# Attention of a transformer layer: router logits by quarters of the row, two row buffers, and another order of the letters of a unit

## The diff under test

Three things are changed in the attention stage. The logits were 16 products (four row tiles, four quarters of the 512 numbers, 128 weights columns against 8 moving columns). Now four products, one for each quarter k of the 512 numbers, have the router's weights (8 columns, filled with zeros to 32) as weights and 512 rows as moving columns; each writes its own 32 partitions of one bank. VectorE copies that bank to SBUF, and a new letter N multiplies it with a constant `fold` that adds the four quarters and turns the result back to rows in partitions. The row buffer SR is doubled, so the next chunk's rows load while the one before is still sent; of the eight sends, four stay in the fourth unit and four go to the first unit of the chunk after. The strings of letters are another order with the same counts of A, B, V and D, and values stand four letters late instead of three. Where SR[:, t, :] stood elsewhere in the stage, SR[:, c % 2, t, :] stands now.

```diff
-    BASE = ["VABBABAB", "AVABAABBAB", "AVABABBAB", "VABBBAABA", "DABBABAAB", "ABBAVVBAB", "BAABBABV", "VAABABBAB",
-            "VABAABBAB", "VVAABABBAB", "VAABBABABAV", "DABABBAAB", "ADABBAABB", "ABADABABAB", "ABBABABAVVVM", "BABBAABAD"]
-    EXTRA = {0: {11: "O", 13: "O", 15: "O"}, 1: {1: "O", 10: "R", 11: "R", 12: "R", 13: "R"}, 2: {0: "L", 8: "K"}, 3: {}}
+    BASE = ["BBABAB", "ABABABVABA", "ABAVABABAB", "ABABAVVBABA", "BABADABBA", "ABBABABVV", "BABABABA", "BABBABVVV",
+            "BBABAB", "ABAVVABABBAA", "BABBAB", "VDAABBAABBVAA", "BADAABBB", "AADABABBAB", "BBAABABAVVVAMA", "BBBAABADA"]
+    EXTRA = {0: {11: "O", 13: "O", 15: "O"}, 1: {1: "O", 10: "R", 11: "R", 12: "R", 13: "R"}, 2: {0: "L", 1: "N", 8: "K"}, 3: {}}
     ORDER = [[BASE[kt] + EXTRA[g].get(kt, "") for kt in range(KT)] for g in range(KV)]
-    TURN, V_LATE, D_LATE = 13, 3, 1
+    TURN, V_LATE, D_LATE = 13, 4, 1
 
...
-    SENDS = {(3, 0): (0,), (3, 1): (1,), (3, 2): (2,), (3, 4): (3,), (3, 5): (4,), (3, 6): (5,), (3, 7): (6,), (3, 9): (7,)}
+    SENDS = {(3, 1): 0, (3, 3): 1, (3, 5): 2, (3, 7): 3}
+    LATE_SENDS = {(0, 1): 4, (0, 3): 5, (0, 5): 6, (0, 7): 7}
...
-        gw = s.sb("gw", [P, DK, E])
+        gw = s.sb("gw", [P, DK, 32])
+        fold = s.sb("fold", [P, E])
...
-        SR = s.sb("SR", [P, TT, D])
+        SR = s.sb("SR", [P, 2, TT, D])
...
-            def load_y(c, first):
-
-                if first:
+            def load_y(c):
+
+                if c == 0:
                     sp.wait_ge(zero_st, 16 * NZ)
-                else:
-                    sp.wait_ge(sent, 16 * 2 * TT * c)
+                elif c >= 2:
+                    sp.wait_ge(sent, 16 * 2 * TT * (c - 1))
                     gate(sp)
-                    sp.wait_ge(src_st, 16 * c)
+                    sp.wait_ge(src_st, 16 * (c - 1))
                 gate(sp)
-                sp.dma_start(SR[:], y_d[bass.ds(c, 1)].rearrange("a (t p) d -> p (a t) d", p=P)).then_inc(y_in, 16)
...
+            nc.gpsimd.tensor_tensor(fold[:], ident[:, 0:E], ident[:, 32:32 + E], ALU.add).then_inc(fold_made, 1)
+            for k in range(2, DK):
+                pool.wait_ge(fold_made, k - 1)
+                nc.gpsimd.tensor_tensor(fold[:], fold[:], ident[:, 32 * k:32 * k + E], ALU.add).then_inc(fold_made, 1)
...
-                if 0 in ns:
-                    pool.wait_ge(placed, PLACED * (c + 1))
-                    gate(pool)
+                pool.wait_ge(placed, PLACED * (c + 1))
+                gate(pool)
                 for n in ns:
                     k, t = n // TT, n % TT
                     nc.gpsimd.indirect_dma_start(
                         out=xe_d, out_offset=bass.IndirectOffsetOnAxis(ap=places[:, 0, k, t:t + 1].bitcast(U32), axis=0),
-                        in_=SR[:, t, :], in_offset=None, bounds_check=E * CAP - 1, oob_is_err=False).then_inc(sent, 16)
+                        in_=SR[:, c % 2, t, :], in_offset=None, bounds_check=E * CAP - 1, oob_is_err=False).then_inc(sent, 16)
...
-                            send(c - 1, SENDS[g, n])
+                            send(c - 1, (SENDS[g, n],))
+                        if (g, n) in LATE_SENDS and c > 1:
+                            send(c - 2, (LATE_SENDS[g, n],))
 
...
+            send(NC - 2, sorted(LATE_SENDS.values()))
...
+            def quarters_out(c, at):
+                count, bank = at
+                dve.wait_ge(a_mm, count + 1)
+                nc.vector.tensor_copy(sq[:], ps_a[:, bank, :]).then_inc(a_read, 1)
...
                             elif what == "L":
+                                quarters_out(c - 1, at)
+                            elif what == "N":
                                 choose(c - 1, at)
...
             def logits(c, at, rows_read):
                 bank = take(at)
                 pe.wait_ge(a_read, rows_read)
-                for t in range(TT):
-                    for k in range(DK):
-                        last = nc.tensor.matmul(ps_a[:, bank, t * E:(t + 1) * E], srT[:, t, k, :], gw[:, k, :], start=(k == 0), stop=(k == DK - 1))
+                for k in range(DK):
+                    last = nc.tensor.matmul(ps_a[32 * k:32 * (k + 1), bank, :], gw[:, k, :], srT[:, :, k, :], start=True, stop=True)
+                last.then_inc(a_mm, 1)
+
+            def logits_summed(c, at, quarters_read):
+                bank = take(at)
+                pe.wait_ge(a_read, quarters_read)
+                for t in range(TT):
+                    last = nc.tensor.matmul(ps_a[:, bank, t * E:(t + 1) * E], sq[:, t * P:(t + 1) * P], fold[:], start=True, stop=True)
                 last.then_inc(a_mm, 1)
```

## The program it belongs to

```python
q = (x @ qw + qb).reshape(B, S, 16, 32).transpose(0, 2, 1, 3)
k = (x @ kw + kb) ...; v = (x @ vw + vb) ...     # 4 heads, each used by 4 query heads
attn = softmax(q k^T / sqrt(32)); out = (attn v) @ ow + ob
src = rmsnorm(x + out, norm1_w)
logits = src @ gate_w                            # 512 -> 8 experts
top 2 of sigmoid(logits), weights, rank in the expert, slot; rows are scattered to their slots
src = rmsnorm(src + experts(rows), norm2_w)
```

## Where the time went without the edit

| | |
|---|---|
| median of three runs | 3558.53 us (3550.74 to 3560.9) |
| profiled execution, and its span | 3558.09 us, 3556.2 us |
| TensorE busy over the span | 3164.5 us (89%) |
| VectorE busy | 2184.4 us (61%) |
| ScalarE busy | 1615.2 us (45%) |
| GpSimd busy | 2012.8 us (57%) |
| additions of weights by GpSimd | 1026.7 us and 586.8 us, 4.58 us each |

### Profiler output for the unedited kernel

One profiled execution on the slowest core, in us unless ns is written; L12 is line 12 of the kernel. 1 busy time (PEld: TensorE's weight loads), 2 busy tenths in 40 slices (PEclk: granted clock), 3 DMA queues, 4 the chain that ended last, 5 costly groups with the idle time before them and its releaser, 6 DMA issues. The chain is left out here.

```text
span 3556.2 us, 47058 instructions
## 1 busy us (share of the span) xinstructions
PE 3164.5 (89%) x16936; PEld 2047.9 (58%) x16936; DVE 2184.4 (61%) x3738; ACT 1615.2 (45%) x3252; POOL 2012.8 (57%) x912
## 2 busy tenths in 40 slices
PE   5877799999999999999999999975999999999900
PEld 4665444554454554544544545434999999999900
DVE  5776788778687778777787877712333333333245
ACT  2332166656555556555565655543334433333311
POOL 2342099879889889889798898871000000000064
PEclk7998599999999999999999999986999999999955
DMA  3443634222222213121121211003222222222066
GB/s 103 154 161 138 167 103 135 59 42 52 49 44 51 49 34 78 22 60 51 31 60 41 54 43 34 13 27 141 72 72 90 78 87 71 94 88 72 27 242 212
DMA packets 199217, 284.62 MB, mean 80 GB/s; under 512 B 86295, under 2 KB 91415, under 8 KB 196485
## 3 DMA queue, kind: packets, MB, share of 16 engines
q1 hardware_dynamic: 176720, 221.11, 21.8%
q0 software_dynamic: 16640, 51.77, 4.0%
q10 hardware_dynamic: 5685, 9.49, 0.7%
HBM read 169.17 MB, written 115.41 MB: 80 GB/s over the span
## 5 line engine op out<-in xcount | busy, mean ns | idle before, releaser
L1132 DVE TENSOR_REDUCE p_mxp<-p_ps_a 128x1 f32<-128x512 f32 x2048 | 1282.0, 681 | 251.7 <-PE p_ps_a L1308 238.5
L1052 ACT ACTIVATE p_PR<-p_ps_b 128x512 f32<-128x512 f32 x2048 | 1065.5, 603 | 787.0 <-PE p_ps_b L1322 773.4
L924 POOL TENSOR_TENSOR p_PP<-p_PP,p_PR 128x2048 f32<-128x2048 f32 x224 | 1026.7, 4583 | 37.8 <-ACT p_PR L1052 14.8
L1308 PE MATMUL p_ps_a<-p_KS,p_QS 96*128 96x512 f32 x2048 | 837.7, 441 | 33.9 <-DMA p_KS<-kh_d 17.0
L1322 PE MATMUL p_ps_b<-p_QS,p_KS 98*128 98x512 f32 x2048 | 761.7, 419 | 6.8 <-ACT p_PR L1052 5.9
L920 POOL TENSOR_TENSOR p_PP<-p_PR 128x2048 f32<-128x2048 f32 x128 | 586.8, 4584 | 214.6 <-ACT p_PR L1052 190.2
L1308 PEld LDWEIGHTS p_ps_a<-p_KS,p_QS 96*128 96x128 f32 x2048 | 391.0, 195 | 476.8 <-DVE p_mxp L1132 311.5
L1561 POOL DMA_DIRECT2D ye_d<-p_YE x80 | 43.3, 541 | 897.8 <-DVE p_YE L1670 897.8
L1328 PE MATMUL p_ps_pv<-p_PR,p_VS 128*32 128x512 f32 x4096 | 525.3, 614 | 0.0
L1322 PEld LDWEIGHTS p_ps_b<-p_QS,p_KS 98*128 98x128 f32 x2048 | 391.8, 192 | 204.6 <-ACT p_PR L1052 119.2
L1606 ACT ACTIVATE p_hf<-p_ps_h 128x384 f32<-128x384 f32 (+1 forms) x256 | 112.0, 438 | 558.6 <-PE p_ps_h L83 553.1
(11 more groups left out here) (169 smaller groups left out, 3398.1 us busy)
## 6 DMA issues: line engine op xcount, KB each, us to landing
p_w_raw<-in_L_ffn_w SPq DMA_DIRECT2D x16, 2048.0 KB, 8.6
xe_d<-p_SR SPq DMA_DIRECT2D x20, 1024.0 KB, 9.3
ye_d<-p_YE POOLq DMA_DIRECT2D x80, 256.0 KB, 2.3
p_QS<-qh_d SPq DMA_DIRECT2D x64, 256.0 KB, 3.9
p_KS<-kh_d SPq DMA_DIRECT2D x64, 256.0 KB, 6.7
p_XE<-xe_d SPq DMA_DIRECT2D x16, 768.0 KB, 7.2
p_X<-in_x SPq DMA_DIRECT2D x8, 1024.0 KB, 7.4
x_d<-p_x SPq DMA_DIRECT2D x8, 1024.0 KB, 4.5
```

Of the source, the lines that this page charges most:

```text
L924: nc.gpsimd.tensor_tensor(PP[:, buf, :, :], PP[:, buf, :, :], PR[:, tile_at(u, tile), :, :], ALU.add).then_inc(add_made, 1)
L1052: nc.scalar.activation(PR[:, tile_at(u, kt), j, :], ps_b[:, n % BK, :], ACT.Exp, scale=SCALE).then_inc(ex_made, 1)
L1132: nc.vector.reduce_max(mxp[:, a // (S // CH), a % (S // CH):a % (S // CH) + 1], ps_a[:, bank, :], AXX).then_inc(a_read, 1)
L1308: nc.tensor.matmul(ps_a[:, bank, :], QS[0:96, g, j, t * P:(t + 1) * P], KS[0:96, g, kb * CH:(kb + 1) * CH], start=True, stop=True).then_in ...
```

## Forecast, written ahead of the run

TensorE was taken to bound the attention stage; logits 5, sends 4 and order 1 us make about 10 us a chunk, 70 us in seven, of which three quarters, 53 us, were counted: 3505 us, range 3468 to 3542.

## Measured

New time over old: 0.9882, so faster.

The kernel after takes 3514.44 us (median of four runs, 3506.59 to 3521.45) against 3556.72 us for the kernel before (four runs, 3550.74 to 3560.9): a ratio of 0.9882, 95% interval 0.9853 to 0.9911, 42 us less. Run again later beside one of the experiments it gave 0.9872 (0.9853 to 0.9891).

A forecast was written before the change was run, and what follows sets the result against it.

The forecast's parts named there:

- TensorE bounds the attention stage: Attention stage, 1000 to 1300 us: TensorE is the limit, busy 98% at a granted clock of 0.97.
- The logits: Logits in each chunk: quarters plus fold save 1.6 us of records and 3.5 us of clock, 5 us.
- The clock term: Behind the logits' narrow records: clock at 0.51 and 0.63 for 4 us each, 3.5 us a chunk counted as saved.
- That narrow products alone lower the clock: Logits: clock falls right behind 32 records of 8 columns; a run a quarter as long was counted to save 3.5 us.
- The sends: Fourth unit's denominators: moving half the sends to the following unit saves 2.3 us of wait and 1.6 of clock, 4 us.
- The order: Value letters: nine runs a unit in place of eleven save 1.5 us a chunk, counted as 1 us for burstier engines.
- The strongest case against the forecast: Attention stage: new order starves TensorE, 4.5 us a unit, 126 us over 28 units, about 3614 us; slower by over 0.3%: 0.07.
- A quarter taken off the sum: Whole gain: three quarters of 70 us counted, 53 us, for VectorE's extra copy and GpSimd as next limit.
- the 70 us: Seven attention chunks: gain of about 10 us each from logits, sends and order, before the quarter was taken off.

## Looking back

### Why the prediction was right, and where it was off

The forecast was a gain of 53 us, to 3505 us, within 3468 to 3542; measured were 3514.44 us, a gain of 42 us. Two parts of the change make all of it, each measured by itself: the logits as wide products, and the row sends spread over two units. Together they took away every stretch of lowered TensorE clock in the attention stage (32.3 us of lost work before, none after), the wait for the sums that GpSimd adds up for the denominators (20.6 us before, none after) and 1.6 us of products a chunk. **Logits by quarters alone took 28 us off (0.992, 0.989 to 0.995), two row buffers with spread sends alone 26 us (0.9927, 0.9899 to 0.9955), and the new order alone added 10 us (1.0028, 1.0013 to 1.0043). The sum is 44 us, the whole change measured 42.** By the plain medians the three are 31.5, 30.6 and -6.5 us, 55.6 us in sum, and the whole change 42 or, run again, 48 us, so that the adding up is known to some 10 us and no better.

- *TensorE bounds the attention stage and a gain on its path is a gain in time.* Right. It was busy 98% of the stage before and after. What the busy share hides is the clock: 32.3 us of work were lost to a lowered clock between 600 and 2270 us (10 us times one minus the granted clock, summed over stretches of 10 us), and none in the kernel after. The stage became 36.7 us shorter between its first and last transposed maxima, which stand ahead of its first and its last unit (1881.0 and 1844.3 us), as much as the two profiled executions differ (3558.09 and 3521.45 us).
- *The logits: 1.6 us a chunk by fewer records, 3.5 us by the clock, 35 us in seven chunks.* The mechanism was right, the size by the middle value a little large: 28 us measured with this part alone, 18 to 39 us by its interval, which holds the 35. The records went from 3.63 us to 1.07 + 0.95 us, the 1.6 us foreseen. The clock term was the one oversized, by the traces. It was taken from one chunk, at 0.51 and 0.63 for two stretches of 4 us, as 24 us for seven; over all chunks the losses in the stretches behind the old logits (the dips) are 20.3 us (3.4 us in five, 1.7 us in two), and with the new logits alone the clock loss of the whole stage fell by 15.2 us, from 32.3 to 17.1, as the dips behind the denominators that wait for GpSimd's sum grew from 12 to 17 us.
- *That narrow products alone lower the clock* was a reading of what stands next to what. For a run of narrow products with their weight loads it is shown by the kernel after with its fold, the small product that adds up the four quarters, done four times over: 3.64 us of 32 records of 8 columns, no idle time ahead, and the clock at 0.59 in the 4 us around and behind its end, with a dip in each of seven chunks, where the kernel after has none behind eight such records. It took about 27 us more than the kernel after, a time that by itself would also allow the added products without the clock (19 to 22 us). The Trainium skill, page "TensorE: Matmul & The Clock Gate", section "What's actually happening", says that the array's clock is gated by its recent activity and knows only full and half rate; by that rule the mixed values here are stretches with both, and the 0.51 of the kernel before is half rate throughout, which agrees. The same page, section "HAM oscillation — how this bites in real kernels", speaks of idle gaps of TensorE as what brings the half rate on, with waits for DMA of about 3 to 5 us in its example. The dips behind the late denominators agree with it in kind, though here waits of up to 3.0 us, and with the sends spread waits of 0.8 and 0.9 us, had a dip behind them. Those behind the narrow run come after stretches with TensorE busy for 4.00 of 4 us, which that section does not speak of.
- *The sends: the denominators' wait and the clock behind it, 4 us a chunk, 28 us.* Right: 26 us with this part alone (16 to 36 us). From 600 to 2270 us the wait for GpSimd's sum fell from 20.6 to 3.0 us and the clock loss behind it from 12.0 to 3.4 us, together 26 us. The reading is that eight sends of 0.99 us in one unit had pushed the addition of 4.6 us past the letter that needs it, and four in each of two units do not; the second row buffer came with the spread sends and was not run apart. The new order shortens this wait too, to 7.1 us by itself, so the two parts overlap here.
- *The order: fewer runs of value letters (the products of attention weights and values), 1 us a chunk, 7 us gained.* Wrong, and this is the step that failed. The order costs: 10 us by itself (5 to 15 us), and 10 us by the medians (3509.39 against 3499.7 us) or 15 us by the ratios when the old order is put back into the kernel after. The forecast priced the change-over between kinds of letters at 1.5 us a chunk and took off only 0.5 us because longer runs leave VectorE and ScalarE burstier. With the other two parts in place the runs showed no saving at all in TensorE's busy time between the first and the last transposed maxima, 1808.4 us with the new order and 1803.2 us with the old, and 13.6 us more of idle time, 35.6 against 22.0 us. Its waits from 600 to 2270 us, nearly all for VectorE and ScalarE, are 28.2 and 16.5 us. That longer runs of value letters, and stretches without any, are what makes them longer is the likely reading and was not tried letter by letter. The strongest case against the forecast, that the new order starves TensorE behind VectorE and ScalarE, had this mechanism, at some ten times its real price (126 us for 28 units).
- *A quarter taken off the sum, for VectorE's extra copy and GpSimd as the next limit.* That the 53 us came near is in part luck: the quarter, 17 us, was taken off for two small terms, and it covered the order, which was not among them. With the logits by quarters alone TensorE's waits for VectorE rose by only 3.8 us, from 9.7 to 13.5 us. GpSimd was busy for 91% of the time from 1000 to 1300 us after the change (273.94 of 300 us) and TensorE had no wait for it from 600 to 2270 us. The two parts that gained brought 54 us of their 63 us, and with the old order in place the whole gain is 58 us (3499.7 against 3557.71 us). What brought the 70 us down to 42 is the order, 17 us away from its forecast, and the clock term.

What stays open: which letters of the new order starve TensorE, whether value letters three late in the new order would be better than four, what the second row buffer is worth without the spread sends, and whether few columns or many weight loads lower the clock. None of these was tried.

### What to carry to other kernels

Look at the granted clock in short stretches, not only at the busy share: here a run of 3.6 us of narrow products and a wait of up to 3 us each left TensorE slow for some microseconds behind them, and the price, 1.7 or 3.4 us, was up to as large as the run itself. Where many narrow products stand together, let the wide operand be the moving one and the narrow one the weights, in column strips, and fold afterwards. Test an order of instructions apart from the changes that come with it; here the kernel is 10 to 15 us faster without it.

### What the runs showed that was not expected

- A clock loss in steps for the same instructions: behind the old logits 3.4 us in five chunks and 1.7 us in two; behind the fold done four times over 3.4 us in one chunk and 1.7 us in six, with a narrow run of the same length (3.64 and 3.63 us). Behind the old logits single losses of 5.1 us (with the spread sends alone) and of 6.9 us (with the new order alone) were met as well. What decides the size is open.
- A short wait can be enough, and need not be: with the sends spread alone, waits of 0.8 and 0.9 us for GpSimd's sum had the clock at 0.62 and 0.66 in the 4 us around and behind them, while waits of 1.0 us for ScalarE in the kernel after had none. What makes the difference is open.
- One dip can grow when another goes: with the new logits alone the dips behind the late denominators were 17 us in place of 12.
- The parts add up within the noise, 28 + 26 - 10 = 44 us against 42 us, though two of them act through the same clock and two on the same wait.
